# Expert tiles with rings of eight, and their results summed and normalized batch by batch inside the turns of linear attention

## The chip, the core and the metric

The kernel runs on one core of a Trainium2 chip. The metric is the device time of one execution in microseconds. TensorE (PE) multiplies matrices, VectorE (DVE) and ScalarE (ACT) work on 128 partitions, GpSimd (POOL) does small arithmetic and issues the indirect DMAs, SyncE (SP) issues the other DMAs. All engines run their own instruction lists and meet at semaphores.

## The reference, cut to what matters

Two post-norm decoder layers over 8 batches of 128 tokens with 256 features. Every layer has three blocks, and each is followed by `x = layernorm(x + block(x))`:

- A and B: softmax attention with 16 heads, then a cross attention with a context.
- C: a mixture of experts. A router takes the 8 best of 64 experts for each token, and the result is the sum of eight weighted expert outputs.
- D: linear attention with rotary embedding, elu features and a gate, in chunks of 64 tokens.
- E: windowed attention with ALiBi biases over tokens and context.
- F: a second mixture of experts with 8 experts, two per token, and a shared expert, computed densely.

The change lies in block C and in the step from C to D. In the reference, C is

```python
probs = softmax(x @ gate_weight.T)
routing_weights, selected = top_k(probs, 8)
routing_weights = routing_weights / routing_weights.sum(-1)
final = sum over the 8 selected experts e of weight_e * ((silu(gate_e) * up_e) @ down_e)
x = layernorm(x + final)
```

## The kernel before, in words

The 1024 x 8 pairs of token and expert are sorted by expert into 127 tiles of 128 rows (`NT`, the largest number that can occur; tiles behind the last used one run on the last expert's weights). DVE builds the lists: `tidx` (tokens of each tile), `eidx` (expert of each tile), `sidx` (where the eight results of each token lie).

**Expert tiles.** For tile i, POOL gathers 128 rows of 320 floats (features and the 64 combine weights) from `token_rows` in DRAM into `xg[i % 4]` (`tile_tokens`, line 2437). SP loads the expert's weights, 640 floats on each of 128 partitions, into `wraw[i % 4]` (`tile_weights`, line 400); it first waits until `down` of tile i-4 is done (`S_down`). PE transposes the rows (`x_T`, line 1185), multiplies by gate and up (`gate_up`, line 1195), transposes the hidden rows of the tile before (`h_T`, line 1204) and multiplies them by the down weights two tiles later (`down`, line 1211). ACT copies and applies silu (`x_copy`, `gate`, `y_copy`: lines 1630, 1637, 1644), DVE picks the token's weight, multiplies and copies (`slot_weights`, `hidden`, `h_copy`: lines 1878, 1887, 1895). The result goes from `yst[i % 4]` to `slot_rows` in DRAM (`tile_rows`, line 407, SP). On SP's list the order is weights of tile i+4, then result of tile i. After tile 8, SP issues all weights and constants of blocks D and E, some 3.5 MB (line 418).

**Results.** POOL waits until all results are stored, then gathers for each batch the eight result rows of every token, eight indirect DMAs for a batch, into `fin[b % 2]` (`token_slots`, line 2447). DVE adds them (`expert_sums`: lines 1916 to 1919, three additions in place and a last one into `zsb`). The layernorm of the first four batches is done for the four together: statistics on DVE, a power on POOL (`pool_roots`, line 2426), one Newton step and the normalization on DVE, transposes on PE (line 1231) and copies on ACT (line 1657). The other four batches are summed in turns 0 to 3 of block D and normalized together in turn 3; PE transposes them in turn 4 (`expert_x_T`, line 779).

**Turns of D.** A turn t takes batch t through the projections (PE lines 744 and 746), rotary (DVE lines 1929 to 1936) and exponentials, and earlier batches through the later steps: masks (line 1947), numerators (PE line 793), output and projection, residual and statistics (lines 1973, 1707, 1710), root on POOL (lines 2297 to 2302) and normalization (line 1987). The lists of all engines are written out in this order by hand. Block E begins with turn 9: `scores(0, 0)` (PE line 928) waits for `alibi_rows`, rows of constants that POOL loads by DMA (lines 2344, 2346) in turns 4 to 6, behind `pool_rstd` of batches 0 to 2.

**Biases of D.** `rows96` and `brow`, split into a high and a low part, are made by POOL between the last gather of tokens and the gathers of results (`pool_biases`, lines 2377 and 2379).

Of the kernel before, what the change touches and what calls it, by code (L numbers as in the profile page):

```python
# [11 lines left out]
I32 = mybir.dt.int32  # L12
# [27 lines left out]
NX = 4  # L40
ROUND = 12582912.0
KR = 100
# [6 lines left out]
def build(nc, a, out):  # L49

    ctx = ExitStack()
    with ctx:
# [166 lines left out]
        def hold(n, width):  # L219
            nonlocal at_  # L220
            out = [held[:, at_ + u * width:at_ + (u + 1) * width] for u in range(n)]
            at_ += n * width
            assert at_ <= held.shape[1]
            return out

        xg, yst = hold(NX, XC), hold(NX, D)
        xT2, sg2, h2, hT2 = hold(2, D), hold(2, I0), hold(2, I0), hold(2, P)
# [3 lines left out]
        fin = [held1[:, u * TOP0 * D:(u + 1) * TOP0 * D] for u in range(2)]  # L231
# [13 lines left out]
        USED = [16 * len(range(k, NT, NX)) for k in range(NX)]  # L245
# [35 lines left out]
        def loaded(eng, layer):  # L281

            eng.wait_ge(S(f"{layer}_loaded"), 16 * len(loads[layer]))

# [94 lines left out]
        def sp_sparse(sp):  # L379
# [14 lines left out]
            def tile_weights(i):  # L394

                expert = sp.value_load(eidx[0:1, i:i + 1], min_val=0, max_val=E0 - 1)
                if i >= NW:
                    sp.wait_ge(S("S_down"), i - NW + 1)
                    settle(sp)
                sp.dma_start(wraw[i % NW][:, 0:CW], a["C_w"][bass.ds(expert, 1)].rearrange("o p n -> p (o n)"))\  # L400
                  .then_inc(S(f"m_w{i % NW}"), 16)

            def tile_rows(i):
# [3 lines left out]
                sp.dma_start(slot_rows[i * P:(i + 1) * P, :], yst[i % NX]).then_inc(S(f"m_t{i % NX}"), 16)  # L407
# [324 lines left out]
        def pe_linear_cross(pe):  # L732
# [16 lines left out]
            def sums(b):  # L749
# [5 lines left out]
                if b == 3:  # L755
                    pe.wait_ge(S("xt"), nb("C", B + 1))
# [15 lines left out]
            def expert_x_T(b0):  # L772

                pe.wait_ge(S("xt"), nb("C", b0 + 1))
                for b in (b0, b0 + 1):
                    pe.wait_ge(S("xn"), nb("C", b + 1))
                    for c in range(C):
                        at_ = (b % 2) * D + c * P
                        mm = pe.transpose(ps[:, 2, at_:at_ + P], X[:, b, c * P:(c + 1) * P], ident[:, :])
                    mm.then_inc(S("xtr"), 1)  # L780
# [236 lines left out]
            pe.wait_ge(S("xt"), nb("C", 5))  # L1017
            pe.wait_ge(S("brow"), 2)
            for t in range(B + 1):
# [9 lines left out]
                if t == 4:  # L1029
                    expert_x_T(4)  # L1030
                if at(t) is not None:
                    if t == 4:
                        pe.wait_ge(S("xt"), nb("C", 7))
# [3 lines left out]
                if t == 4:  # L1037
                    expert_x_T(6)
# [108 lines left out]
        def pe_sparse(pe):  # L1147
# [40 lines left out]
            def gate_up(i):  # L1188

                pe.wait_ge(S(f"m_w{i % NW}"), 16 * (i // NW + 1))  # L1190
# [3 lines left out]
                for c in range(C):  # L1194
                    mm = pe.matmul(ps[:, 2 + i % 2, 0:2 * I0], xT2[i % 2][:, c * P:(c + 1) * P],  # L1195
                                   wraw[i % NW][:, c * 2 * I0:(c + 1) * 2 * I0], start=(c == 0), stop=(c == C - 1))
# [9 lines left out]
            def down(i):  # L1206
# [4 lines left out]
                pe.matmul(ps[:, 6 + i % 2, 0:D], hT2[i % 2][0:I0, :], wraw[i % NW][0:I0, C * 2 * I0:CW], start=True,  # L1211
# [12 lines left out]
            for b in range(4):  # L1224
                pe_keep_pace(pe, 0, 20)
            for b in range(4):
                pe.wait_ge(S("xn"), nb("C", b + 1))
                if b == 0:
                    pe.wait_ge(S("S_y"), NT)
                for c in range(C):  # L1230
                    mm = pe.transpose(ps[:, 2 * c, b * P:(b + 1) * P], X[:, b, c * P:(c + 1) * P], ident[:, :])
                mm.then_inc(S("xtr"), 1)
# [177 lines left out]
        def act_linear_cross(act):  # L1410
# [27 lines left out]
            def expert_x(b):  # L1438

                act.wait_ge(S("xtr"), nb("C", b + 2))  # L1440
                act.activation(XT[:, :, b * P:(b + 2) * P].rearrange("p c (n q) -> p c n q", n=2),
                               ps[:, 2, :].rearrange("p (n c q) -> p c n q", c=C, n=2), ACT.Copy)\
                   .then_inc(S("xt"), 2)
# [91 lines left out]
            for t in range(B + 1):  # L1535
# [7 lines left out]
                if t == 4:  # L1543
                    expert_x(4)
# [5 lines left out]
                if t == 4:  # L1550
                    expert_x(6)
# [71 lines left out]
        def act_sparse(act):  # L1623
# [15 lines left out]
            def y_copy(i):  # L1639

                act.wait_ge(S("S_down"), i + 1)
                if i >= NX:
                    act.wait_ge(S(f"m_t{i % NX}"), 16 * (i // NX))
                act.activation(yst[i % NX], ps[:, 6 + i % 2, 0:D], ACT.Copy).then_inc(S("S_y"), 1)  # L1644
# [10 lines left out]
            act.wait_ge(S("xtr"), nb("C", 4))  # L1655
            for c in range(C):
                act.activation(XT[:, c, 0:HALF], ps[:, 2 * c, :], ACT.Copy).then_inc(S("xt"), 2)
# [213 lines left out]
        def dve_sparse(dve):  # L1871
# [24 lines left out]

            dve.wait_ge(S("S_tables"), TABLE["expert_columns"])
            slot_weights(0)
            for s in range(NT + 1):
# [4 lines left out]
                if s < NT:  # L1904
                    hidden(s)

        def expert_sums(dve, b):

            def then(ins, n):

                ins.then_inc(S("S_tables"), 1)
                dve.wait_ge(S("S_tables"), TABLES + 3 * b + n)

            t = fin[b % 2]
            dve.wait_ge(S(f"S_x{b % 2}"), USED[b % 2] + 16 * TOP0 * (b // 2 + 1))
# [713 lines left out]
```

## Time and profile before

| | us |
|---|---|
| median of 3 runs | 1098.8 (1096.12 to 1101.08) |
| the profiled execution | 1097.69 |
| its span, first to last instruction | 1095.9 |
| expert tiles, first to last transposition and result | 222 to 611 |
| gathers of results | 613 to 702 |
| block D until the first scores of E | 671 to 761 |

Busy time in the span: PE 829.9 us (76%), DVE 544.7 (50%), ACT 435.0 (40%), POOL 324.4 (30%). The 16 DMA engines moved 121.05 MB. The busy share of an engine is a mean over stages of very different kinds; the expert tiles and the step into block D have to be read as stretches of their own. A row of the timeline names an engine, a line of the kernel, an operation and its buffers; what stands in brackets is the idle time of the engine in front of it and what ended it.

### The profile page before, as it was taken

The numbers are of one execution on the slowest core, as the hardware profiler recorded it, in microseconds if no ns is written. First come the engines' busy times: TensorE is split into PE (matmuls) and PEld (weight loads), VectorE is DVE, ScalarE is ACT, GpSimd is POOL, SyncE is SP. The second block draws the span as 40 slices with busy tenths as digits, with TensorE's granted clock in tenths as the row PEclk, the third lists the DMA queues.
The fourth block names the chain that finished last, engine by engine and source line by source line (L and its number), as shares of the span: only waits on it lengthen the run. The fifth ranks groups of instructions, "written<-read, shape, count | busy, mean of one in ns | idle before, by whom it ended". The sixth has DMA issues, their size and how long they took to land. (4 is left out here: it accounts for less than half of the span.)

```text
span 1095.9 us, 19301 instructions
## 1 busy us (share of the span) xinstructions
PE 829.9 (76%) x5734; PEld 633.4 (58%) x5734; DVE 544.7 (50%) x1870; ACT 435.0 (40%) x1033; POOL 324.4 (30%) x505
## 2 busy tenths in 40 slices
PE   6999997662665565766655805689999998999994
PEld 5788884351544454544444402356778786688883
DVE  3776786921222222222223124767888884555555
ACT  4778772031333233333222102123477775432231
POOL 1121222041233333233223476632100103344340
PEclk9999998887899999899888956889999999999997
DMA  6000000169688878788777332201111112375501
GB/s 222 2 2 2 2 21 30 49 175 255 188 226 221 228 214 223 209 230 223 188 182 173 110 105 77 68 6 27 41 31 38 34 25 74 62 166 120 112 20 39
DMA packets 73033, 121.05 MB, mean 110 GB/s; under 512 B 15337, under 2 KB 43797, under 8 KB 72798
## 3 DMA queue, kind: packets, MB, share of 16 engines
q1 hardware_dynamic: 63482, 90.46, 29.8%
q0 software_dynamic: 9456, 29.44, 11.4%
q8 instruction: 45, 0.74, 0.3%
q14 instruction: 50, 0.41, 0.1%
HBM read 95.51 MB, written 19.57 MB: 105 GB/s over the span
## 5 line engine op out<-in xcount | busy, mean ns | idle before, releaser
L1195 PE MATMUL ps<-wraw,held 128*128 128x192 f32 x508 | 127.1, 377 | 153.8 <-DMA wraw<-in_C_w 153.7
L2437 POOL DMA_INDIRECT held<-token_rows,f x127 | 120.3, 948 | 294.0 <-DVE held L1878 172.5
L1195 PEld LDWEIGHTS ps<-wraw,held 128*128 128x128 f32 x508 | 88.7, 209 | 181.7 <-DMA wraw<-in_C_w 181.5
L1895 DVE COPY held<-ps 96x128 f32<-96x128 f32 x127 | 36.5, 288 | 290.0 <-PE ps L1204 290.0
L1637 ACT ACTIVATE held<-ps 128x96 f32<-128x96 f32 x127 | 31.9, 251 | 222.4 <-PE ps L1195 222.4
L1142 PE MATMUL ps<-shared 128*128 128x512 f32 x408 | 100.3, 395 | 0.0
L2297 POOL TENSOR_SCALAR newton<-agg 128x1 f32<-128x1 f32 x32 | 7.1, 223 | 290.5 <-DVE agg L1710 290.4
L1142 PEld LDWEIGHTS ps<-shared 128*128 128x128 f32 x408 | 77.1, 190 | 17.8 <-issue 1.5
L1211 PE MATMUL ps<-wraw,held 96*128 96x256 f32 x254 | 82.9, 410 | 0.0
L2447 POOL DMA_INDIRECT held<-slot_rows,sidx x64 | 62.7, 979 | 33.5 <-issue 18.8
L1644 ACT ACTIVATE held<-ps 128x256 f32<-128x256 f32 x127 | 48.8, 384 | 45.0 <-PE ps L1211 45.0
L1630 ACT ACTIVATE held<-ps 128x256 f32<-128x256 f32 x127 | 48.1, 378 | 38.8 <-PE ps L1185 38.1
L2034 DVE CUSTOM_DVE_ANT_0 ps<-ps,c_smask_bf 128x256 f32<-128x256 f32 x128 | 52.0, 448 | 15.2 <-PE ps L933 15.2
L510 PE MATMUL ps<-c_ident_bf 128*128 128x512 bf16 x207 | 53.8, 401 | 2.1 <-DVE mcol L2028 1.0
L1185 PE MATMUL ps<-c_ident,held 128*128 128x128 f32 x254 | 52.6, 291 | 2.8 <-DMA held<-token_rows,f 2.8
L1672 ACT ACTIVATE shared<-pT 128x512 fp32r<-128x512 f32 x34 | 21.5, 633 | 73.1 <-DVE pT L2236 73.1
L1185 PEld LDWEIGHTS ps<-c_ident,held 128*128 128x128 f32 x254 | 38.6, 153 | 19.1 <-DMA held<-token_rows,f 3.5
L1726 DVE TENSOR_REDUCE mx<-ps 128x8 f32<-128x1024 f32 x32 | 39.0, 1220 | 21.2 <-PE ps L584 21.2
L2399 POOL CAST shared<-wraw 128x512 fp32r<-128x512 f32 (+1 forms) x34 | 23.8, 700 | 76.5 <-PE ps L1246 72.6
L1211 PEld LDWEIGHTS ps<-wraw,held 96*128 96x128 f32 x254 | 41.8, 207 | 5.9 <-DVE held L1895 0.3
L1246 PE MATMUL ps<-shared 128*128 128x512 f32 x136 | 42.4, 393 | 0.2 <-DVE al L2239 0.2
L2239 DVE TENSOR_TENSOR al<-pT,shared 128x512 fp32r<-128x512 f32 x34 | 30.4, 893 | 23.8 <-ACT shared L1672 23.8
(278 smaller groups left out, 1952.2 us busy)
## 6 DMA issues: line engine op xcount, KB each, us to landing
wraw<-in_C_w SPq DMA_DIRECT2D x127, 320.0 KB, 3.7
slot_rows<-held SPq DMA_DIRECT2D x127, 128.0 KB
kbd<-combine_F SPq DMA_DIRECT2D x15, 512.0 KB
wraw<-in_F_w SPq DMA_DIRECT2D x17, 384.0 KB, 6.9
kbd<-kbd SPq DMA_DIRECT2D x96, 32.0 KB, 1.9
held<-token_rows,f POOLq DMA_INDIRECT x127, 4.7
kT<-kbd SPq DMA_DIRECT2D x48, 32.0 KB, 1.8
c_ctx_t<-in_ctx_t SPq DMA_DIRECT2D x1, 1024.0 KB, 8.5
```

The costliest lines, as they stand in the source:

```text
L510: pe.matmul(ps[:, bank, :], ident16[:, :], bc(ident16[:, :], 1, 4), start=True, stop=True, skip_group_check=True)
L1142: mm = pe.matmul(GU[t][s], w[u][:, (c * 2 + s) * P:(c * 2 + s + 1) * P], xx[:, c, t * HALF:(t + 1) * HALF], start=(i == 0), stop=(i == 5))
L1185: mm = pe.transpose(ps[:, i % 2, c * P:(c + 1) * P], xg[i % NX][:, c * P:(c + 1) * P], ident[:, :])
L1195: mm = pe.matmul(ps[:, 2 + i % 2, 0:2 * I0], xT2[i % 2][:, c * P:(c + 1) * P], wraw[i % NW][:, c * 2 * I0:(c + 1) * 2 * I0], start=(c == 0 ...
L1211: pe.matmul(ps[:, 6 + i % 2, 0:D], hT2[i % 2][0:I0, :], wraw[i % NW][0:I0, C * 2 * I0:CW], start=True, stop=True).then_inc(S("S_down"), 1)
L1246: mm = pe.matmul(Y[:, 2 * m + t, :], w[u][:, (4 + m) * P:(5 + m) * P], x_[t][:, :], start=(first(x) and i == 0), stop=False, skip_group_ch ...
L1630: act.activation(xT2[i % 2], ps[:, i % 2, 0:D], ACT.Copy).then_inc(S("S_xt"), 1)
L1644: act.activation(yst[i % NX], ps[:, 6 + i % 2, 0:D], ACT.Copy).then_inc(S("S_y"), 1)
L1726: dve.reduce_max(mx[u][:, :], s3, AX.X).then_inc(S("mx"), 1)
L2034: top_ = dve.tensor_tensor_reduce(s_, s_, smask[1][:, :], 1.0, float(LOWEST), ALU.add, ALU.max, accum_out=m4[:, g0 + k % 3 - 1, 1, o:o + 1])
L2437: pool.indirect_dma_start(xg[i % NX], None, token_rows, bass.IndirectOffsetOnAxis(tidx[:, i:i + 1], 0))\
L2447: pool.indirect_dma_start(fin[b % 2][:, k * D:(k + 1) * D], None, slot_rows, bass.IndirectOffsetOnAxis(sidx[:, col:col + 1], 0))\
```

## The change

Rings of eight instead of four for the gathered tokens (`xg`) and for the expert weights (`cw`: the four `wraw` and four pieces of `held1`; their semaphores are those of earlier loads). Results keep a ring of four (`NY`). Small buffers move into `e[1]` and `f[1]`. The result rows get four buffers (`fin`: two in `held1`, two in `held0`). The sum, the statistics, the root (on DVE: a bit pattern as a first value and three Newton steps) and the normalization of a batch become one sequence of 17 DVE instructions; batch 0 is done before D, batch t+1 in turn t. PE transposes and ACT copies one batch in each turn. POOL no longer does roots of C, and the ALiBi rows are loaded in turns 7 to 9. The biases of D are made by DVE at tile 48. After the tiles PE issues 60 matmuls that keep it busy instead of 80.

```diff
-NX = 4
+NX = 8
+NY = 4
+NC = 8
+RSQRT = float(0x5f3759df)
...
+        hT2 = [f[1][:, u * P:(u + 1) * P] for u in range(2)]
+        cw = [w[:, 0:CW] for w in wraw] + [held1[:, u * CW:(u + 1) * CW] for u in range(NC - NW)]
...
-        fin = [held1[:, u * TOP0 * D:(u + 1) * TOP0 * D] for u in range(2)]
+        fin = [m[:, u * TOP0 * D:(u + 1) * TOP0 * D] for m in (held1, held0) for u in range(2)]
...
             def tile_weights(i):
...
-                if i >= NW:
-                    sp.wait_ge(S("S_down"), i - NW + 1)
+                if i >= NC:
+                    sp.wait_ge(S("S_down"), i - NC + 1)
                     settle(sp)
...
-            for i in range(NW):
+            for i in range(NC):
                 tile_weights(i)
             for i in range(NT):
-                if i + NW < NT:
-                    tile_weights(i + NW)
+                if i + NC < NT:
+                    tile_weights(i + NC)
                 tile_rows(i)
...
+            def expert_x_T(b):
+
+                pe.wait_ge(S("S_tables"), summed(b, "xn"))
...
+                for c in range(C):
+                    mm = pe.transpose(ps[:, 2, D + c * P:D + (c + 1) * P], X[:, b, c * P:(c + 1) * P], ident[:, :])
+                mm.then_inc(S("S_xtr"), 1)
...
+            expert_x_T(0)
             for t in range(B + 1):
...
                 if at(t) is not None:
-                    if t == 4:
-                        pe.wait_ge(S("xt"), nb("C", 7))
+                    pe.wait_ge(S("S_xt"), NT + t + 1)
                     project(t)
...
+                if at(t + 1) is not None:
+                    expert_x_T(t + 1)
...
-            for b in range(4):
-                pe_keep_pace(pe, 0, 20)
-            for b in range(4):
-                pe.wait_ge(S("xn"), nb("C", b + 1))
...
+            pe_keep_pace(pe, 0, 60)
...
             def y_copy(i):
...
-                if i >= NX:
-                    act.wait_ge(S(f"m_t{i % NX}"), 16 * (i // NX))
...
+                if i >= NY:
+                    act.wait_ge(S(f"m_t{i % NY}"), 16 * (i // NY))
...
+                if s == 48:
+                    biases()
 
         def expert_sums(dve, b):
...
+            t, v_, p_, t0 = fin[b % 4], *(newton8[:, n, b:b + 1] for n in (0, 1, 2))
+            dve.wait_ge(S(f"S_x{b % 4}"), GATHERED[b % 4] + 16 * TOP0 * (b // 4 + 1))
+            then(dve.tensor_tensor(t[:, 0:4 * D], t[:, 0:4 * D], t[:, 4 * D:8 * D], ALU.add), "half")
+            then(dve.tensor_tensor(t[:, 0:2 * D], t[:, 0:2 * D], t[:, 2 * D:4 * D], ALU.add), "quarter")
+            then(dve.tensor_tensor(t[:, 0:D], t[:, 0:D], X[:, b, :], ALU.add), "pair")
+            then(dve.tensor_tensor(t[:, 0:D], t[:, 0:D], t[:, D:2 * D], ALU.add), "z")
+            then(dve.bn_stats(stats8[:, b, :], t[:, 0:D]), "stats")
+            then(dve.bn_aggr(agg8[:, b, :], stats8[:, b, :]), "agg")
+            then(dve.tensor_scalar(v_, agg8[:, b, 1:2], EPS, None, ALU.add), "v")
+            then(dve.tensor_scalar(t0.bitcast(I32), v_.bitcast(I32), 1, None, ALU.logical_shift_right), "bits")
+            then(dve.tensor_scalar(p_.bitcast(I32), t0.bitcast(I32), -1.0, RSQRT, ALU.mult, ALU.add), "seed")
+            w_ = newton8[:, 4, b:b + 1]
+            then(dve.tensor_scalar(w_, v_, -0.5, None, ALU.mult), SUM["seed"] + 1)
+            for n in range(3):
+                then(dve.tensor_scalar(t0, p_, p_, w_, ALU.mult, ALU.mult), SUM["seed"] + 2 * n + 2)
+                q_, p_ = p_, (newton8[:, 3, b:b + 1], newton8[:, 1, b:b + 1], rstd8[:, b:b + 1])[n]
+                then(dve.scalar_tensor_tensor(p_, t0, 1.5, q_, ALU.add, ALU.mult), SUM["seed"] + 2 * n + 3)
+            dve.tensor_scalar(X[:, b, :], t[:, 0:D], agg8[:, b, 0:1], rstd8[:, b:b + 1], ALU.subtract, ALU.mult)\
+               .then_inc(S("S_tables"), 1)
...
-                if t < 4:
-                    expert_sums(dve, 4 + t)
-                if t == 3:
-                    variances(dve, "C", 1)
-                    roots(dve, "C", 1)
-                    four_normalized(dve, "C", 1)
+                if at(t + 1) is not None:
+                    expert_sums(dve, t + 1)
...
             for t in range(4, B + 4):
                 pool_rstd(pool, "D", t - 4, t % 2)
-                if t < 7:
-                    alibi_rows(t - 4)
+                if 7 <= t < 10:
+                    if t == 7:
+                        pool.wait_ge(S("S_tables"), summed(B - 1, "xn"))
+                        settle(pool)
+                    alibi_rows(t - 7)
...
             def token_slots(b):
 
-                if b >= 2:
-                    pool.wait_ge(S("z"), nb("C", b))
+                if b >= 4:
+                    pool.wait_ge(S("S_tables"), summed(b - 4, "xn"))
                     settle(pool)
...
-            for b in range(5):
+            for b in range(B):
                 token_slots(b)
-            pool.wait_ge(S("S_x0"), USED[0] + 16 * TOP0 * 3)
-            pool_roots(pool, "C", 0)
-            for b in range(5, B):
-                token_slots(b)
...
+            for k in range(4):
+                pool.wait_ge(S(f"S_x{k}"), GATHERED[k] + 16 * TOP0 * 2)
```

## Rows read from the trace of the kernel before

**Rows 1.** The page's part 2, DMA: busy tenths in 40 slices of the span.

```profile
DMA  6000000169688878788777332201111112375501
```

**Rows 2.** Who waited for whom: engine, line, awaited; us, times, longest.

```profile
PEld ps L1195 <- DMA wraw<-in_C_w: 181.5, 113, 17.2
POOL held L2437 <- DVE held L1878: 172.5, 97, 3.7
```

**Rows 3.** Windows of the tile stage, all instructions: busy us, PEclk, DMA share, GB/s.

```profile
222.00:520.00 298.00, 178.52 (x899) 139.98 (x899) 71.82 (x403) 93.15 (x301) 97.11 (x103) 0.93 0.80 219
520.00:611.00 91.00, 55.50 (x249) 43.30 (x250) 21.70 (x105) 25.51 (x82) 25.02 (x24) 0.87 0.72 179
490.00:520.00 30.00, 18.50 (x99) 14.36 (x99) 7.83 (x44) 9.95 (x33) 10.06 (x11) 1.00 0.85 220
```

**Rows 4.** The same two stretches, line 1195 alone (four matmuls a tile).

```profile
222.00:520.00 298.00, 97.63 (x400) 67.63 (x400) 0.93 0.80 219
520.00:611.00 91.00, 29.47 (x108) 21.07 (x108) 0.87 0.72 179
```

**Rows 5.** Timeline of the tiles: a weight load, and the matmul for it.

```profile
401.71 0.35 SPq L400 DMA_DIRECT2D wraw<-in_C_w  x1
...
405.06 0.92 PE L1195 MATMUL ps<-wraw,held 128*128 128x192 f32 x4 [1.22 <-DMA wraw<-in_C_w]
```

**Rows 6.** Windows of 4 us: PEclk, DMA share, GB/s.

```profile
16.00:20.00 4.00, 1.00 1.02 397
260.00:264.00 4.00, 0.65 1.05 321
472.00:476.00 4.00, 1.00 0.90 280
```

**Rows 7.** Timeline behind the loads of line 418, PE and SP.

```profile
268.29 0.34 SPq L400 DMA_DIRECT2D wraw<-in_C_w  x1
...
274.16 1.65 PE L1195 MATMUL ps<-wraw,held 128*128 128x192 f32 x4 [16.99 <-DMA wraw<-in_C_w]
```

**Rows 8.** Timeline of POOL, gathers of results.

```profile
613.27 0.99 POOL L2447 DMA_INDIRECT held<-slot_rows,sidx  x1 [10.68 <-DMA slot_rows<-held]
614.56 0.94 POOL L2447 DMA_INDIRECT held<-slot_rows,sidx  x1 [0.30 <-issue]
```

**Rows 9.** Timeline of DVE: sums, small instructions of the root, statistics.

```profile
624.80 1.23 DVE L1916 TENSOR_TENSOR held<-held 128x1024 f32<-128x1024 f32 x1 [15.43 <-DMA held<-slot_rows,sidx]
...
627.25 0.43 DVE L1919 TENSOR_TENSOR pT<-held 128x256 f32<-128x256 f32 x1
...
666.65 0.16 DVE L2208 TENSOR_TENSOR newton<-newton 128x4 f32<-128x4 f32 x1 [6.74 <-POOL newton L2426]
666.92 0.16 DVE L2210 SCALAR_TENSOR_TENSOR newton<-newton 128x4 f32<-128x4 f32 x1
...
714.41 0.43 DVE L1707 BATCH_NORM_STATS2 stats<-z 128x6 f32<-128x256 f32 x1
```

**Rows 10.** Timeline of block D: one turn on DVE; PE at batch 7 and at E.

```profile
734.18 0.69 DVE L1947 TENSOR_TENSOR oT<-ps,arena 128x512 f32<-128x512 f32 x1 [1.21 <-PE ps L767]
...
741.84 0.69 DVE L1947 TENSOR_TENSOR oT<-ps,arena 128x512 f32<-128x512 f32 x1 [1.21 <-PE ps L767]
...
745.70 0.48 PE L744 MATMUL ps<-shared 96*128 96x512 f32 x1
...
760.67 0.75 PE L928 MATMUL ps<-kT,shared 100*128 100x128 f32 x4
```

**Rows 11.** Timeline of POOL: root of batch 5, ALiBi loads; then their landing (DMA issues).

```profile
760.87 0.22 POOL L2297 TENSOR_SCALAR newton<-agg 128x1 f32<-128x1 f32 x1 [3.36 <-DVE agg L1710]
762.65 0.19 POOL L2302 TENSOR_TENSOR rstd<-newton 128x1 f32<-128x1 f32 x1
...
739.77 1.02 POOL L2346 DMA_DIRECT2D kT<-in_E_krow  x2
kT<-in_E_krow POOLq DMA_DIRECT2D x6, 6.0 KB, 2.8
```

More of the change, by code:

```diff
@@ L222, in hold @@
             at_ += n * width
-            assert at_ <= held.shape[1]
+            assert at_ <= held.shape[1], at_
             return out
-        xg, yst = hold(NX, XC), hold(NX, D)
-        xT2, sg2, h2, hT2 = hold(2, D), hold(2, I0), hold(2, I0), hold(2, P)
+        xg, yst = hold(NX, XC), hold(NY, D)
+        xT2, sg2, h2 = ([e[1][:, at_ + u * w:at_ + (u + 1) * w] for u in range(2)]
+                        for at_, w in ((0, D), (2 * D, I0), (2 * D + 2 * I0, I0)))
+        hT2 = [f[1][:, u * P:(u + 1) * P] for u in range(2)]
+        cw = [w[:, 0:CW] for w in wraw] + [held1[:, u * CW:(u + 1) * CW] for u in range(NC - NW)]
         picked, wcol = hold(2, E0), hold(1, NX)[0]
@@ L244, in build @@
         SUMS = {"counts": 1, "slots": 2, "ends": 3, "experts": 4}
-        USED = [16 * len(range(k, NT, NX)) for k in range(NX)]
+        GATHERED = [16 * len(range(k, NT, NX)) for k in range(NX)]
+        STORED = [16 * len(range(k, NT, NY)) for k in range(NY)]
+        WEIGHED = [16 * len(range(k, NT, NC)) for k in range(NC)]
         token_rows = nc.dram_tensor("token_rows", [T, XC], F32).ap()
@@ L283, in loaded, with weights_sem, weights_before, summed @@
             eng.wait_ge(S(f"{layer}_loaded"), 16 * len(loads[layer]))
+        def weights_sem(i):
+            k = i % NC
+            return S(f"m_w{k}") if k < NW else S(f"A{k - NW}_loaded")
+        def weights_before(i):
+            k = i % NC
+            return 0 if k < NW else 16 * len(loads[f"A{k - NW}"])
+        def summed(b, what):
+            return TABLES + SUM["xn"] * b + SUM.get(what, what)
         def settle(eng):
@@ L1210, in down @@
                     pe.wait_ge(S("S_y"), i - 1)
-                pe.matmul(ps[:, 6 + i % 2, 0:D], hT2[i % 2][0:I0, :], wraw[i % NW][0:I0, C * 2 * I0:CW], start=True,
+                pe.matmul(ps[:, 6 + i % 2, 0:D], hT2[i % 2][0:I0, :], cw[i % NC][0:I0, C * 2 * I0:CW], start=True,
                           stop=True).then_inc(S("S_down"), 1)
@@ L1542, in act_linear_cross @@
                     high_queries(0)
-                if t == 4:
-                    expert_x(4)
+                if at(t) is not None:
+                    expert_x(t)
                 if at(t) is not None:
@@ L1654, in act_sparse @@
                     y_copy(s - 2)
-            act.wait_ge(S("xtr"), nb("C", 4))
-            for c in range(C):
-                act.activation(XT[:, c, 0:HALF], ps[:, 2 * c, :], ACT.Copy).then_inc(S("xt"), 2)
+            act.sem_inc(S("xt"), B)
         def act_moe(act, L):
@@ L1895, in h_copy, with biases @@
                 dve.tensor_copy(hT2[i % 2][0:I0, :], ps[0:I0, 4 + i % 2, 0:P]).then_inc(S("S_ht"), 1)
+            def biases():
+                loaded(dve, "D")
+                dve.tensor_copy(rows96, braw[:, :]).then_inc(S("brow"), 1)
+                dve.wait_ge(S("brow"), 1)
+                dve.tensor_tensor(brow[32:33, :], braw[32:33, 0:5 * D], brow[32:33, :].bitcast(F32), ALU.subtract)\
+                   .then_inc(S("brow"), 1)
             dve.wait_ge(S("S_tables"), TABLE["expert_columns"])
@@ L2275, in _ @@
             dve_sparse(dve)
-            for b in range(4):
-                expert_sums(dve, b)
-            variances(dve, "C", 0)
-            roots(dve, "C", 0)
-            four_normalized(dve, "C", 0)
+            for name in ("z", "y", "xtr", "stats", "agg", "rstd", "xn"):
+                dve.sem_inc(S(name), B)
+            dve.sem_inc(S("newton"), 5 * B)
+            expert_sums(dve, 0)
             dve_linear_cross(dve)
```

85 lines of the change are left out of this document (24 added, 61 removed).

## The prediction

> **What bounds the kernel now.** I read the page's slices first, then the waits, then windows of the stretch that they point to. The DMA row stands at 7 to 8 tenths from slice 9 to slice 21, and nowhere else for long [rows 1]. These are the expert tiles, 389 us of a span of 1095.9 us. In the waits the largest sum there is the weight load of line 1195 on DMA, 113 waits and 181.5 us; the gathers on POOL wait for the buffers that line 1878 frees, 97 times [rows 2]. So PE waits for weights. But whether the weights come late because they are asked for late, or because the DMA engines can't bring them sooner, is what decides this change, and the waits don't tell.
>
> The windows do in part. From 222 to 520 us the DMA share is 0.80, and 100 tiles pass (400 matmuls, four a tile); from 520 to 611 it is 0.72, and 27 pass [rows 3, 4]. So there is a fifth to a quarter of DMA time unused while PE waits. A load is asked for when `down` of the tile four before is done; it was issued at 401.71 and its matmul began at 405.06, 3.35 us later, with 1.22 us of waiting [rows 5]. A ring of four lets a load be in flight for two tile steps at most, so the latency, not the throughput, sets the step. In an undisturbed window 11 tiles take 30 us, 2.73 us each, with PE at full clock and busy 18.50 us, 1.68 us a tile [rows 3]. PE is not the bound.
>
> One event stands apart: behind tile 8 SP issues all loads of D and E, the load for tile 13 is issued only at 268.29, and PE waits 16.99 us [rows 7].
>
> The profiled execution took 1097.69 us (span 1095.9 us and 1.8 around it); the median of the runs is 1098.8, so the sum below, made against 1097.7, holds for both within 0.1%.
>
> **Expert tiles, part by part.** DMA time that the stage needs: 298 us x 0.80 + 91 us x 0.72 = 238 + 66 = 304 us of all engines [rows 3], with the 3.5 MB of D and E in it (12.5 us at the 280 GB/s of the fastest window [rows 6]). The rest, 291 us, is 2.29 us a tile. With eight buffers six loads can be asked for ahead, the gathers too, and the waits of 172.5 us on POOL go. What is late next is the DMA engines themselves. How full can they be? In stretches with much queued the share reached 1.02 and 1.05 [rows 6]; the fastest window of the tiles that I read, 280 GB/s, has 0.90. The result ring stays at four, and this holds the fill below one: a result goes out on SP behind the load of the tile eight ahead, and ACT can't copy the result four tiles later before it has landed. With n loads in front of it, four steps must hold n x 2.29 us and a landing of about 3.35 us (that of a load, the nearest row [rows 5]); at a step of 2.41 us n is 2.7. That is more than the load and a half in flight now (3.35 us over a step of 2.73 us), less than six. I take a share of 0.95: 304 / 0.95 = 320 us. The first eight loads now lie ahead of the stage, four more than before: 1.3 MB, 5 us less. At its end some 6 us pass with no DMA wanted. Stage 321 us, **-68 us**. Bounds: 0.88 (just under that window) gives 345 + 1, -43 us; 1.08 (just over the fullest one) gives 281 + 1, -107 us.
>
> The long wait falls within this sum: six tiles are loaded when the loads of D and E go out, four more than now, so PE has work for about four steps more, and the DMA engines are busy meanwhile anyway.
>
> Edits at no cost here: the buffers' new places; `biases` on DVE at tile 48, a copy of 1408 columns and a row of 1280, about 3 us once (512-column instructions took 0.69 us on DVE [rows 10]), hidden by loads that run ahead; without that cover 3 us. On POOL the biases lay under the 10.68 us wait for the last store [rows 8], so taking them away there gains nothing. The 20 matmuls less after the tiles were beside the gathers.
>
> **Results and block D.** I count from the first gather of results to the first scores of E: now 760.67 - 613.27 = 147.4 us [rows 8, 10]. After: batch 0 has landed 11.5 us after the first gather (624.80 - 613.27), as now [rows 8, 9]. The chain on DVE: the four additions 624.80 to 627.68, 2.9 us; statistics, aggregate and the normalization at about 0.45 us each, the length of a 256-column instruction, 1.3 us; ten small ones at 0.27 us from start to start, 2.7 us [rows 9]. In all 6.9 us. The small ones are [128 x 1] and the row is [128 x 4]; bounds are their length alone, 0.16 us, and 0.46 us, the spacing of additions, so 5.8 to 8.8 us for the chain.
>
> A turn of D takes 741.84 - 734.18 = 7.66 us where no sums lie in it [rows 10]. The chain lies on the turn's path: project(t) waits for the normalized batch, rotary for project(t), and the next chain stands behind rotary on DVE. So a full turn is 7.66 + 6.9 = 14.6 us; turns 0 to 3 have no residual, statistics and normalization yet, some 1.4 us less, 13.2. Batch 7 is normalized at 11.5 + 6.9 + 4 x 13.2 + 3 x 14.6 = 114.8 us. The gathers are not what is late: at 1.29 us each [rows 8] a batch lands every 10.3 us. But POOL is: it issues all 64 gathers (83 us), waits for the landing and clears three tiles before it takes the root of D's batch 0, which DVE wants at the end of turn 4, at 18.4 + 52.8 + 14.6 = 85.8 us. Behind that wait stand all of DVE's turns. I take 3 us (0 to 8). Then 118 us, 3.5 us for transposes, copy and the first projection, and 15.0 us from there to E as now (760.67 - 745.70 [rows 10]).
>
> The ALiBi rows move from turns 4 to 6 to turns 7 to 9. The third load is now issued behind the root of D's batch 5, which began at 760.87 and ended at 762.84 [rows 11], and E's first scores, at 760.67 now, wait for it: 2.2 us root, 1.5 us for three issues at 0.51, 2.8 us landing [rows 11]: E begins 6.6 us later (5 to 9). Queued behind it on PE are the queries of batch 1, and for these SP's copies. Sum: 118 + 3.5 + 15 + 6.6 = 143.1, against 147.4: **-4 us**. With the bounds of chain, root and loads, -15 to +18; PE at half clock in the first turns is in the upper end.
>
> Forecast: 1097.7 - 68 - 4 = 1025.7, rounded with the execution's scatter to **1025 us**.
>
> **Rivals.**
> 1. *The DMA engines have no more to give in this mix.* For it: 0.85 is where the share stands when tiles pass undisturbed [rows 3], and loads, stores and gathers of three kinds of rows share each engine. Then the step stays 2.73 us, and only four tiles' worth of the long wait (11 us) and the 5 us of early loads go, and 4 in D: 1078 us. Against: PE's waits follow the issue of a load by its latency, and with a full queue the share did pass one.
> 2. *Transfers are faster than their share says once many are queued.* At 16 to 20 us they ran at 397 GB/s [rows 6]; a tile moves 320 + 160 + 128 KB = 0.62 MB, 1.57 us. Then the engines bind: 1.68 us of PE and about 0.1 of hand-over, 127 x 1.8 = 229 us, 13 for D and E: -147 us, 947 us in all. Against: that rate was seen for long rows alone, with no stores and gathers. The Trainium skill (DMA: Bandwidth & Descriptors, Specifications) gives some 358 GB/s of HBM for a core; by it a tile would take an estimated 1.74 us and end in the same place. No window of the tiles shows such a rate: 280 GB/s is the fastest shown [rows 6].
> 3. *Slower: results stand behind loads.* If six loads lie in front of each store, its round trip is 6 x 2.29 + 3.35 = 17 us, a ring of four passes a tile in 4.3 us, the stage takes 546 us, and the kernel 1251. It decides from the point where the round trip is over four of today's steps, 12.2 us, four loads. Against: DMA work for four tiles is 9.2 us, so a stage that slowed would drain the queue, and the loop settles near n = 2.7. The Trainium skill (DMA: Bandwidth & Descriptors, Queues, rings and completion order) has the rule behind it: on each DMA engine the descriptors of one queue are consumed in order. The trace agrees so far: the load issued behind those of D and E took 5.9 us until its matmul, not 3.35 [rows 5, 7].
>
> **How the numbers follow.** Forecast 0.77, rival 1 0.13, rival 2 0.05, rival 3 0.03, and 0.02 for the gains of the tiles eaten by D to within 0.5% (5.5 us, what a measurement can tell from no change). Faster 0.95, same 0.02, slower 0.03. The forecast's own range is 978 (share 1.08, D at its best) to 1066 (share 0.88, D at +10). To leave out no more than two in ten it reaches up to rival 1 and gives up a little of the lower end: 982 to 1078.
>
> **What would show it.** In the tiles: DMA share 0.92 to 1.0, step 2.3 to 2.5 us, waits of line 1195 under 60 us in sum, waits of ACT for stored results in their place. No wait of 17 us. In D: turns 13 to 15 us long, sum chains of 6 to 7.5 us on DVE, gathers in one row without a gap, a wait of DVE for POOL's root in turn 4, a wait of E's first scores for ALiBi rows. It would be wrong if the share stays at 0.83 with a full ring, if the rate goes over 300 GB/s, or if a turn is longer than 17 us.

## The result and the profile after

The changed kernel takes 978.5 us (median of four runs, 976.5 to 986.5) against 1097.5 for the kernel before: ratio 0.894, interval 0.887 to 0.902. The forecast was 1025 us, the range 982 to 1078. The direction was right and the forecast gain was too small: 119 us came where 72 were forecast. The profiled execution took 979.0 us (span 977.2), so a sum of differences of the two traces must give 118.7 us.

The page of the changed kernel, part 2 (DMA busy in tenths of 40 slices) and part 3 (queue: packets, MB, share of 16 engines' span):

```profile
DMA  7000000138999999999733310111111122665401
...
q1 hardware_dynamic: 63482, 90.46, 30.4%
q0 software_dynamic: 9456, 29.44, 11.7%
```

Where the row of before has 7 and 8 [rows 1], there are now nines. Packets and bytes are the same, and the span is an eighth shorter, yet the shares have hardly risen. So the engines spent less time on the same transfers. The windows say when (us, busy time of PE, PEld, DVE, ACT, POOL with counts, granted clock, DMA share, GB/s):

```profile
250.00:280.00 30.00, 17.31 (x88) 14.96 (x88) 7.42 (x40) 8.36 (x29) 9.04 (x10) 0.77 0.96 291
280.00:310.00 30.00, 26.07 (x153) 21.75 (x151) 13.38 (x68) 13.33 (x50) 16.06 (x17) 1.00 1.02 360
...
400.00:430.00 30.00, 20.52 (x99) 16.72 (x99) 8.58 (x44) 9.08 (x33) 10.87 (x12) 0.84 1.00 237
```

Nine matmul instructions make a tile. From 280 us on 17 tiles pass in 30 us, 1.76 us each, where 11 passed before [rows 3], at 360 GB/s. From 400 us on it is 11 tiles again, at 237 GB/s, although the share is still 1.00: a full share at two thirds of the rate. Both are in the experiments below. The waits (engine, line, awaited: us, times, longest), against [rows 2]:

```profile
ACT held L1653 <- DMA slot_rows<-held: 139.3, 101, 13.5
POOL held L2454 <- DVE held L1885: 91.0, 49, 13.4
...
PEld ps L1215 <- issue: 66.3, 53, 12.9
PE ps L1215 <- issue: 53.8, 40, 12.7
```

ScalarE now waits for stored results, as forecast. At the gate and up matmuls (line 1195 before, 1215 now) the waits of the weight loads (PEld) are down from 181.5 us to 66.3, but not gone: the profile names nothing that ended them ("issue"). In ny8 and weights6 below, where it does, the waits at this place are for weights, so here they probably are too. The span divides so: the tiles begin 3.6 us earlier (218.8 against 222.4), and from there to the first gather of results it is 271.5 us instead of 390.9, **-119.4**; from that gather to the first scores of E 151.7 instead of 147.4, **+4.3**; the rest is 335.2 us in both. Four of the ten runs of turns_only below were in a slower state of the chip, and their times and profile are left out.

### The profile page after: what moved, and what is told of

It is laid out like the page before. It is cut to its first block and busy times, and to the rows that moved or that the text cites. A ratio compares the mean times of both kernels' runs of the same rounds, so it can differ in the third digit from the quotient of the medians.

```text
span 977.2 us, 19319 instructions
## 1 busy us (share of the span) xinstructions
PE 811.5 (83%) x5713; PEld 627.1 (64%) x5714; DVE 566.8 (58%) x1944; ACT 424.3 (43%) x1037; POOL 319.0 (33%) x501
## 5 line engine op out<-in xcount | busy, mean ns | idle before, releaser
L1653 ACT ACTIVATE held<-ps 128x256 f32<-128x256 f32 x127 | 48.7, 383 | 148.8 <-DMA slot_rows<-held 139.3
L1215 PE MATMUL ps<-wraw,e 128*128 128x192 f32 x256 | 60.1, 361 | 36.7 <-issue 36.6
L1894 DVE SCALAR_TENSOR_TENSOR e<-e,held,ps 128x96 f32<-128x96 f32 x127 | 39.3, 309 | 86.5 <-ACT e L1646 85.8
L1162 PEld LDWEIGHTS ps<-shared 128*128 128x128 f32 x408 | 76.4, 188 | 17.5 <-issue 1.5
L1902 DVE COPY f<-ps 96x128 f32<-96x128 f32 x127 | 36.5, 287 | 78.0 <-PE ps L1224 78.0
L1215 PEld LDWEIGHTS ps<-wraw,e 128*128 128x128 f32 x256 | 44.6, 209 | 43.3 <-issue 42.5
L1215 PE MATMUL ps<-held,e 128*128 128x192 f32 x252 | 55.9, 346 | 17.9 <-issue 17.2
L1639 ACT ACTIVATE e<-ps 128x256 f32<-128x256 f32 x127 | 48.1, 379 | 40.1 <-PE ps L1205 40.0
L1215 PEld LDWEIGHTS ps<-held,e 128*128 128x128 f32 x252 | 41.0, 197 | 24.3 <-issue 23.8
L534 PE MATMUL ps<-c_ident_bf 128*128 128x512 bf16 x187 | 49.1, 402 | 2.0 <-DVE mcol L2056 1.0
```

The source lines that it names most:

```text
L534: pe.matmul(ps[:, bank, :], ident16[:, :], bc(ident16[:, :], 1, 4), start=True, stop=True, skip_group_check=True)
L1162: mm = pe.matmul(GU[t][s], w[u][:, (c * 2 + s) * P:(c * 2 + s + 1) * P], xx[:, c, t * HALF:(t + 1) * HALF], start=(i == 0), stop=(i == 5))
L1639: act.activation(xT2[i % 2], ps[:, i % 2, 0:D], ACT.Copy).then_inc(S("S_xt"), 1)
L1653: act.activation(yst[i % NY], ps[:, 6 + i % 2, 0:D], ACT.Copy).then_inc(S("S_y"), 1)
L1894: dve.scalar_tensor_tensor(h2[i % 2], sg2[i % 2], wcol[:, i % NX:i % NX + 1], ps[:, 2 + i % 2, I0:2 * I0], ALU.mult, ALU.mult).then_inc(S( ...
```

## The experiments

Times are medians; the ratio to the kernel before, taken among runs on the same chip, is what to compare. Its interval is 0.004 to 0.011 to either side.

| kernel | us | ratio | first gather of results, us | from there to E's scores, us |
|---|---|---|---|---|
| before | 1097.5 | 1 | 613.3 | 147.4 |
| changed | 978.5 | 0.894 | 490.3 | 151.7 |
| rings_only | 973.9 | 0.894 | 488.2 | 147.5 |
| turns_only | 1091.6 | 1.001 | - | - |
| weights4 | 1094.9 | 1.008 | 603.1 | 153.1 |
| weights5 | 1026.8 | 0.943 | 536.6 | 154.5 |
| weights6 | 991.6 | 0.913 | 498.0 | 154.6 |
| gathers4 | 982.9 | 0.901 | 492.1 | 154.7 |
| ny8 | 979.2 | 0.902 | 483.9 | 155.1 |
| spread_rows | 949.3 | 0.874 | 455.9 | 151.4 |
| spread_weights | 979.0 | 0.901 | 484.5 | 154.5 |
| four_spread | 1079.6 | 0.992 | 588.5 | 154.2 |
| paced | 971.6 | 0.889 | 495.1 | 142.6 |
| order | 973.5 | 0.893 | 483.7 | 147.7 |
| loads | 969.4 | 0.888 | 484.4 | 143.8 |
| best | 936.6 | 0.858 | 455.3 | 140.8 |
| best2 | 931.4 | 0.857 | 453.9 | 134.2 |

The first gather comes between 483.7 and 495.1 us in the eight kernels whose tiles differ in nothing that mattered, and the stretch behind it takes 151.4 to 155.1 us in the nine whose turns are those of the changed kernel; single profiles can't tell less than that.

### Which half, and which ring

```diff
# rings_only, on the kernel before
+NX = 8; NY = 4; NC = 8      # with the new places of weights and tile operands
# turns_only, on the changed kernel
-NX = 8; NC = 8
+NX = 4; NC = 4
```

> Only the rings of eight for weights and gathers (result ring four, tile operands moved as in the change) on the kernel before; sums, normalization and POOL's roots of the old step and the biases on POOL stay as before. Theory (all of the surplus is in the tiles: the DMA engines' time for a tile shrinks when more transfers are outstanding, from 304 us / 127 = about 2.4 us to about 1.8 us for the first 93 tiles): the first result gather comes about 120 us earlier than in the kernel before, the stretch of the old step C to D is unchanged, the time is 971 to 983 us. Rival (part of the 47 us that were not forecast comes from the sums within the turns or from the biases that left POOL): 1000 to 1030 us here.

> The changed kernel with both rings back at four: sums and normalization within the turns, roots on VectorE, biases in tile 48. Theory (the turns cost about 4 us from the first result gather to the scores of E, as the trace of the changed kernel has it, 151.7 against 147.4 us): tile stage as in the kernel before, time 1095 to 1106 us. The prediction's own term (-4 us) would give 1090 to 1095 us. Rival (the surplus is here): 1050 us or less.

The rings alone give 0.894, the turns alone 1.001. All of the gain is the rings'; the first gather moved by 125 us in rings_only, and the stretch behind it stayed (147.5). The rival that looked for the surplus in the turns is out. The time of turns_only can't tell 4 us more from 4 us less, since its interval is 0.997 to 1.005. The profiles speak against my -4 us: against rings_only the stretch is 4.2 us longer in the changed kernel, and 3.9 to 7.6 us in the eight others with its turns.

```diff
# weights4                    # gathers4
-NC = 8                       -NX = 8
+NC = 4                       +NX = 4
```

> The changed kernel with the weight ring at four, gathers at eight. Theory A (PE's wait for weights, 181.5 us in the kernel before, is what bound, and a deeper weight queue is what fills the engines): most of the gain is lost, 1070 to 1100 us, PE waits for weights again. Rival B (each outstanding byte counts alike: 320 KB weight loads and 160 KB gathers): a third of the gain stays, about 1060 us. Rival C (the gathers' depth is what counts): 980 to 1000 us.

> The changed kernel with the gather ring at four, weights at eight. Theory A: nearly all of the gain stays, 978 to 990 us. Rival B: two thirds of the gain, about 1015 us. Rival C: 1070 to 1100 us, with tiles waiting for gathered rows.

Theory A holds: with weights at four nothing is left of the gain (1.008), with gathers at four nearly all stays (0.901). So the gathers' ring was not what bound, and neither were the biases, which rings_only leaves on POOL.

### How a ring's depth becomes time

```diff
# weights6                    # weights5
-NC = 8                       -NC = 8
+NC = 6                       +NC = 5
```

> The changed kernel with a weight ring of six. Theory (a ring of four is a loop: a load may start when its buffer's last matmul has run, and four tiles at 2.8 us make 11.2 us from one load into a buffer to the next; a ring of six spreads the same loop over six tiles, 1.87 us, and the engines can do 1.76): 1.8 to 1.95 us a tile from 280 to 400 us, share 0.95 or more, time 980 to 1000 us. Rival (the engines' work is 2.29 us a tile, as the prediction had it): 2.3 us a tile, about 1025 us. Rival (rate grows in proportion to the loads outstanding): half of the gain, about 1035 us.

> The changed kernel with a weight ring of five. Theory V (a buffer is freed by the down matmul two steps after its tile's first matmul, so n buffers give only n-2 loads in flight; one round is 1.7 us from a tile's first matmul to the freed buffer's load and then the landing, 3.7 us at ring four: 5.4/2 = 2.7 us a tile there, as seen): with three in flight and a landing of 4.2 to 4.8 us, 1.97 to 2.17 us a tile from 310 to 400 us, about 1010 to 1030 us in all, and the queue's time for a packet between 88 ns (ring four) and 71 ns (rings six and eight). Rival U (the loop is n tiles long, 11.2 us): 2.24 us a tile, 1035 to 1050 us. Rival (a fixed 2.29 us a tile): 2.3 us or more.

Six buffers give four fifths of the gain (0.913), five half (0.943); the rival of a fixed 2.29 us a tile is out. A load and its use, in the kernel before (start, us, engine, line; in brackets the wait ahead):

```profile
331.16 0.92 PE L1195 MATMUL ps<-wraw,held 128*128 128x192 f32 x4 [1.54 <-DMA wraw<-in_C_w]
332.03 0.60 PE L1211 MATMUL ps<-wraw,held 96*128 96x256 f32 x2
334.21 0.92 PE L1195 MATMUL ps<-wraw,held 128*128 128x192 f32 x4 [1.36 <-DMA wraw<-in_C_w]
...
336.22 0.92 PE L1195 MATMUL ps<-wraw,held 128*128 128x192 f32 x4 [0.33 <-DMA wraw<-in_C_w]
```

```profile
332.86 0.34 SPq L400 DMA_DIRECT2D wraw<-in_C_w  x1
```

The `down` of 332.03 frees a buffer, SP asks for the next load at 332.86, and that load is used at 336.22, two tiles after the matmul of 331.16. The round is 1.70 us (331.16 to 332.86) and 3.36 us to its use: 5.06 us for two tiles here, 5.6 on the mean of 2.80 (80 us over the 28.6 tiles counted below). This is the two steps of the prediction: with n buffers a load is asked for n - 2 tiles ahead. With five, the load of 330.70 us feeds the matmul of 335.83 (5.13 us), so (1.7 + 5.1)/3 = 2.27 us a tile at that place, and 2.22 is the measured mean. But that load landed later than most. The loads of weights5 from 310 to 390 us (number, KB, median us to landing):

```profile
wraw<-in_C_w SPq DMA_DIRECT2D x29, 320.0 KB, 3.9
held<-in_C_w SPq DMA_DIRECT2D x7, 320.0 KB, 5.4
```

With 4.2 us, the mean over these loads, theory V gives (1.7 + 4.2)/3 = 1.97 us, and the measured 2.22 lies above its 1.97 to 2.17. Rival U names 2.24. The time does not decide either: 1026.8 us is V's 1010 to 1030, but 0.943 of 1097.5 is 1035, where U's range begins. So it is shown that the depth of the weight ring sets the step up to six buffers; which of the two formulas gives the step is not shown.

From 310 to 390 us, one row of the windows for each kernel (before, weights5, weights6, changed):

```profile
310.00:390.00 80.00, 49.15 (x257) 38.04 (x255) 20.73 (x116) 26.34 (x87) 26.45 (x28) 0.98 0.80 218
```

```profile
310.00:390.00 80.00, 61.01 (x324) 49.39 (x324) 27.97 (x146) 33.03 (x109) 33.93 (x36) 0.96 0.91 278
```

```profile
310.00:390.00 80.00, 70.35 (x401) 57.73 (x401) 33.66 (x178) 40.03 (x132) 41.47 (x44) 1.00 1.00 347
```

```profile
310.00:390.00 80.00, 71.02 (x411) 58.83 (x409) 37.95 (x183) 36.25 (x135) 43.29 (x46) 1.00 1.02 350
```

A ninth of PE's count is tiles: 28.6, 36.0, 44.6, 45.7. Share times 80 us over tiles is the engines' time for a tile: **2.24, 2.02, 1.79 and 1.79 us**. The bytes of a tile are the same in all four. So a share of 0.80 did not mean that a fifth was free: it meant that each transfer was in the engines longer. The queue of loads and stores, q1, shows it for one packet (before, then changed; queue: packets, MB, share of 16 engines' 80 us):

```profile
q1 hardware_dynamic: 8040, 12.79, 54.9%
q0 software_dynamic: 1333, 4.56, 24.4%
```

```profile
q1 hardware_dynamic: 12874, 20.47, 72.1%
q0 software_dynamic: 2169, 7.42, 29.0%
```

0.549 x 16 x 80 us / 8040 = 87 ns a packet before, 72 ns now, 78 with five buffers, 71 with six. The gathers' queue, q0, falls in the same way, from 234 to 171 ns a packet, and to 180 ns in gathers4, whose gathers have a ring of four as before.

```diff
# ny8: eight buffers for results, in a tile that is free then
-NY = 4
+NY = 8
```

> The changed kernel with a ring of eight for the results too. Theory (with eight loads the DMA engines are the bound from 280 to 400 us, share 1.02; ScalarE's 139 us of waits for stored results are the place where that shows, not a cause): 1.7 to 1.8 us a tile stays there, the wait moves to another engine (weights at PE or rows at VectorE), the time is within 5 us of the changed kernel. Rival (the result ring of four binds): 1.45 to 1.6 us a tile, 15 to 30 us less.

0.902, no faster. ScalarE's wait for stores is gone, and the waits at the gate and up matmuls are as long as in the changed kernel, 39.4 + 24.1 = 63.5 us for weights in the old and the new buffers:

```profile
PEld ps L1226 <- DMA wraw<-in_C_w: 39.4, 25, 15.4
PEld ps L1226 <- DMA held<-in_C_w: 24.1, 27, 3.8
```

So the result ring of four sets nothing, and theory D holds against its rival. That the DMA engines alone are the bound is not shown. From 280 to 370 us the share is 1.02, but PE is busy 78.4 of these 90 us in the changed kernel and 81.0 in spread_weights below, with 454 and 475 matmuls, and no run here settles which of the two sets the step.

### Why the last 34 tiles are slow

The reference's routing fills 93 tiles with these inputs; 34 of 127 hold no token, and the fall at 400 us is at tile 93. Lanes without a token gather row 0, and tiles without tokens load the last expert's weights.

```diff
# spread_rows: lanes without a token gather row p of lane p
-tidx = sum(hot * token)
+s = sum(hot * (token + 1));  tidx = s - 1 where s > 0, else lane
# spread_weights
-eidx = min(ended, 63)
+eidx = ended where ended < 64, else tile - 64
```

> The changed kernel, but lanes of tiles that hold no token gather 128 different rows instead of all row 0 (31 per cent of the lanes of the 93 used tiles, all lanes of the 34 unused tiles at the end). Theory G (the last 34 tiles take 2.73 us each instead of 1.76 because all their gathers read one row): they fall to about 1.8 us, 30 us less, and the used tiles gain a little. Rival H (because all 34 load the same expert's weights): no change. Rival K (neither: their stores or PE's clock): no change.

> The changed kernel, but each unused tile loads another expert's weights instead of all those of the last expert; the gathers stay on row 0. Theory G: no change, the last 34 tiles stay at 2.7 us. Rival H: they fall to about 1.8 us, 30 us less. Both in part: 10 to 20 us each.

Theory G holds for the last tiles and H falls: 0.874 against 0.901. That the used tiles gain too is not shown: from 280 to 370 us 474 matmuls pass with spread rows, and 454 to 475 in the seven kernels of the same depth without them and with the same loads behind tile 8. The last tiles with spread rows (windows; then the queues from 400 to 450 us):

```profile
400.00:430.00 30.00, 26.97 (x156) 22.45 (x157) 13.77 (x70) 13.84 (x51) 16.06 (x17) 1.00 1.02 369
```

```profile
q0 software_dynamic: 1156, 3.94, 21.1%
```

and the gathers of the changed kernel, 404 to 464 us:

```profile
q0 software_dynamic: 1102, 3.74, 41.6%
```

0.416 x 16 x 60 us / 1102 = 362 ns a packet where all read one row, 146 ns where they don't. With the rows spread the tiles take 1.73 us there too. Loading the same 320 KB again and again costs nothing measurable.

> The changed kernel with rings of four and the spread rows. Theory V (at ring four the landing of the weights sets the step, and the engines have room): the used tiles stay at 2.5 to 2.8 us although the gathers take less engine time, the last 34 fall from about 3 us to the same, 5 to 25 us less than with rings of four alone. Rival (engine time is work that must be paid, so that what the gathers save comes back): the used tiles fall to 2.3 us or less, 45 us or more less.

This is the same edit with rings of four. Its used tiles stay at 2.73 us (99 matmuls in 30 us), the last 34 come down to that too, and it gains 1% (0.992 against 1.001 in turns_only):

```profile
310.00:340.00 30.00, 18.49 (x99) 14.37 (x99) 7.85 (x44) 10.06 (x34) 10.39 (x11) 1.00 0.84 235
```

As theory V has it, engine time that is saved where the landing of the weights sets the step buys nothing there.

### The turns of D, and two loose ends

In the changed kernel, the ways into turns 4 and 5 on VectorE, and into turn 4 on TensorE:

```profile
572.01 0.69 DVE L1957 TENSOR_TENSOR e<-ps,arena 128x512 f32<-128x512 f32 x1 [3.91 <-PE ps L770]
...
588.15 0.69 DVE L1957 TENSOR_TENSOR e<-ps,arena 128x512 f32<-128x512 f32 x1 [3.92 <-PE ps L770]
```

```profile
564.57 0.69 PE L802 MATMUL ps<-c_ident,c_x_rows 128*128 128x128 f32 x2 [3.92 <-DVE c_x_rows L1948]
...
568.36 3.62 PE L770 MATMUL ps<-arena,c_x_t 128*128 128x512 f32 x4
```

PE waits 3.92 us for the chain, then runs project at the lower clock, 1.2 of 2.4 GHz (four matmuls in 3.62 us, 1.88 when it is warm), and VectorE waits 3.9 us for that. The granted clock of turns 4 and 5 is 0.73 and 0.69 on the mean.

```diff
# paced: ahead of TensorE's wait for the next batch
+if at(t - 5) is not None: wait for D's batch t - 5 ("xt")
+pe_keep_pace(pe, 7, 12)
# order: masks inside the chain, transposes ahead of project
 then(... t[:, D:2 * D] ...), "z")
+linear_masks(b - 2)
 then(dve.bn_stats(...
...
+expert_x_T(t)
 pe.wait_ge(S("S_xt"), NT + t + 1)
```

> The changed kernel with twelve idle matmuls of 128x512 on TensorE in every turn of linear attention ahead of its wait for the normalized batch (about 5 us at half clock, 2.6 at full). Theory P (the turns grew from 13.4 to 16.5 us because TensorE, after 4 to 5 us of waiting for the chain, runs project at half clock, granted 0.69 to 0.77, while VectorE waits 4 us for it): the clock of these turns rises to 0.95 or more, project takes 1.5 to 2 us less, turns of 14 to 14.6 us, 6 to 12 us less in all. Rival Q (the order of the loop sets it: chain, masks, numerators, project, one after the other on two engines): the clock rises but the time changes by less than 4 us.

> The changed kernel with two things moved inside a turn: VectorE's masks of the batch before stand between the four sums and the normalization of the next batch instead of behind the whole chain, and TensorE's transposes of the next expert result stand right ahead of its projection instead of at the end of the turn before. Theory Q (VectorE and TensorE wait for each other once in a turn, 4 to 5 us each, because numerators come behind the chain): VectorE's wait for project falls from 4 us to under 1, turns fall towards VectorE's busy time of 11.3 us, 20 to 28 us less. Theory P (half clock): TensorE still waits in each turn and stays at half clock, 0 to 8 us less.

Paced: in the profiles the stretch falls from 151.7 to 142.6 us, 9.1 less, inside theory P's 6 to 12 and below all nine kernels with the old turns. In the ratios the gain, 0.894 to 0.889, is inside the intervals. The clock rises less evenly than P wanted (0.75 to 1.00), and turn 2 grew from 15.0 to 16.1 us. A warm turn in its windows:

```profile
589.50:603.10 13.60, 11.04 (x68) 5.97 (x67) 11.29 (x32) 3.02 (x8) 1.71 (x6) 1.00 0.00 1
```

13.6 us instead of 16.5 for the same turn. Order: the stretch is 4.0 us shorter, not the 20 to 28 of theory Q. Its turns are 13.4 to 13.7 us until turn 4, which takes 18.7:

```profile
573.04 0.41 DVE L2016 TENSOR_SCALAR c_x_rows<-z,agg,rstd 128x256 f32<-128x256 f32 x1 [2.27 <-POOL rstd L2326]
```

The quicker loop runs into the wait for POOL's root that I had forecast for the change itself, and PE, which transposes that batch ahead of the expert's, waits 5.83 us there (2.83 a turn later, where the root is in time). Theory Q falls at its price.

```diff
# loads
-if i == 8: all loads of D and E
+if 8 <= i < 8 + len(later): load later[i - 8]
-if 7 <= t < 10: ... alibi_rows(t - 7)
+if t == 6: wait for the last normalized batch; alibi_rows(0), (1), (2)
```

> The changed kernel with the ALiBi rows issued behind the last normalized expert batch, all three together, and the loads for the next two layers issued one to a tile from tile 8 on instead of all behind tile 8. If the rows are what delays the first scores (6.90 us of wait): that wait goes, 4 to 7 us less, next late is VectorE's or ScalarE's work for the scores. If the 12.66 us wait of TensorE at 264 us is SyncE's issue time (16 us for the block): another 8 to 12 us less; if it is the DMA engines' work for these bytes (share 0.96 there): under 4 us less.

The wait for ALiBi rows is gone, and the stretch is 7.9 us shorter. The hole behind tile 8 is gone too (the longest wait there is 2.4 us, it was 12.66), and from 250 to 280 us the engines move 374 GB/s instead of 291:

```profile
250.00:280.00 30.00, 21.07 (x121) 17.07 (x119) 10.62 (x53) 10.55 (x41) 12.46 (x14) 1.00 1.05 374
```

But the first gather comes at 484.4 us, no earlier than in ny8 (483.9), which has the hole. From 250 to 310 us both pass 252 matmuls (241 in the changed kernel): in loads the bytes for D and E now take engine time from the tiles behind 280 us, 131 matmuls there instead of 153. So the 8 to 12 us of the reading as issue time did not show; that as DMA work, under 4 us, fits. Whether the hole is worth a few us is below what these profiles tell.

> The changed kernel with the spread rows, the moved masks and transposes, the early ALiBi rows and the loads one to a tile, all together. If each is worth alone what it is worth here: 30 us for the rows, the sum of the two runs before for the others, 905 to 930 us. If they cover each other: 930 to 945 us.

> The changed kernel with the spread rows, the idle matmuls in the turns, the early ALiBi rows and the loads one to a tile; masks and transposes stay where the change has them. If the order of the turn and the idle matmuls repair the same wait, this is within 5 us of the version with the moved masks (937 us). If the moved masks brought VectorE's wait for POOL's root into the loop (2.27 us in a turn) and the idle matmuls don't: 925 to 932 us.

Both beat the changed kernel: 0.858 and 0.857. Idle matmuls and no new order make the stretch 134.2 us, the new order 140.8, in one profile each; the ratios of the two kernels are equal within their intervals, so the time doesn't settle whether both repair the same wait. In the profiles the gains add: 490.3 - 453.9 = 36 us in the tiles (34 with spread_rows alone), 151.7 - 134.2 = 17.5 behind them (9.1 and 7.9 with paced and loads alone). In the ratios it is 0.894 to 0.857, some 41 us.

## Why the prediction was wrong, step by step

1. **The step that failed: DMA time that the stage needs, 304 us, 2.29 us a tile.** I took share times time [rows 3] as work that any fill must pay, so that the gain could come from the idle fifth alone. The engines' time for a tile was 1.79 us with weight rings of six and eight. The fill itself came near the 0.95 that I took (0.96 to 1.02), though the result ring did not hold it below one; 1.79 at 1.02 is the 1.76 us of the windows, where 2.41 was forecast. The stage is then 93 x 1.76 + 34 x 2.73 us and the long wait of 12.66, 269 of the measured 271.5. My own rows spoke against a fixed work: rate over share is 219/0.80 = 274 GB/s over the tiles [rows 3], but 311 in the window at 0.90 and 389 in the fullest one [rows 6]. The prediction also named 280 GB/s the fastest rate of the tiles, where the same rows show 321 in them, with the loads of D and E. Its own sign of being wrong, a rate over 300 GB/s, came. The lower end of the forecast's own range, 978, lies at the measured time by luck: it asks for a share of 1.08 and for D at its best, and neither came.
2. "The latency, not the throughput, sets the step", at ring four: shown by weights4, weights5 and four_spread. That a load is asked for two steps ahead is in the rows of the load and its use.
3. **Rival 2 had the mechanism for the used tiles, at 0.05.** It said 1.8 us a tile and 947 us; its argument was the 397 GB/s of [rows 6]. The kernel missed that by the last 34 tiles: 34 x (2.73 - 1.76) = 33 us. spread_rows, which mends these, takes 949.3. Its bound was PE, at 1.68 us and a hand-over; PE was busy 1.55 us a tile (71.02 us over 45.7), and whether PE or the full DMA engines set the 1.76 is open. By the Trainium skill (DMA: Bandwidth & Descriptors, Specifications), 358 GB/s of HBM a core, I had 1.74 us a tile; the tiles reached 350 to 360 and 369 with spread rows, so the figure is near, but no ceiling here: 369 lies 3% over it, and the 397 of [rows 6] 11%.
4. Rival 1 (no more to give, 1078) had a share of 0.85 as its reason, and fell with step 1. Rival 3 (stores behind loads): ScalarE does wait 139 us for stores, but ny8 shows that this sets nothing.
5. The unused tiles: [rows 3] showed 0.72 and 179 GB/s from 520 us on. I gave no reason for it and carried it into the sum as work.
6. The long wait, 16.99 us, became 12.66, not the mostly absorbed one that I forecast: SP still issues from 241.2 to 257.4 us. What it costs with full engines is below what the runs tell.

```profile
264.08 1.62 PE L1215 MATMUL ps<-wraw,e 128*128 128x192 f32 x4 [12.66 <-issue]
```

7. D, -4 us forecast, +4.3 measured. Chain 6.25 us (6.9 forecast). POOL's stall: 3 forecast, none came, since the turns were slower. ALiBi: 6.6 forecast, 6.90 measured. **The term that missed is the rest of a turn, 7.66 us**: taken from a turn that ran at full clock (granted 1.00 from 734.2 to 749 us, which holds the turn of [rows 10]). Without the chain the turns took 7.2 us at first and 10.2 in turn 5, 13.4 to 16.5 with it, where 13.2 and 14.6 were forecast, and turn 6, with first work of E in it, took 19.3: the sign of a turn longer than 17 us came too. Batch 7 was normalized 122.7 us after the first gather instead of 118, and from there to E, ALiBi aside, it was 22.1 us instead of 18.5. paced, which gives part of the clock back, takes 9.1 us out; its turn at full clock, 13.6 us, is 7.35 without the chain.

These forecasts stood: gathers in one row without a gap, no gain from the biases, and ScalarE's waits for stores; the waits at line 1195 fell, but at 66.3 us not under the 60 forecast.

## What to carry to other kernels

Before calling an engine's spare share a limit on the gain, ask whether its busy time per transfer is a constant: compare it in windows of different queue depth, and price the full queue both by share times time and by the best rate seen: here these gave 2.29 and 1.57 us a tile, and 1.76 came. Count how far ahead a ring asks for its loads from the rows (issue to use), since buffers held by later stages don't count. Look for padding that reads one address: it cost 1% of the time with rings of four, 3% with eight.

## What the runs showed of the hardware that I had not expected

- A DMA queue's time for the same packets fell as loads were asked for further ahead: 87, 78, 71 and 72 ns with weight rings of four, five, six and eight. These ask two, three, four and six tiles ahead; by the median landing over the step, an estimate, some 1.3, 1.9, 3 and 3.6 loads were on their way at a time. Why is open: whether a packet's time holds a wait that overlaps was not tried.
- Gathers of one row from all lanes took 362 ns a packet, of 128 rows 146 ns, and the weight loads beside them landed after 12.2 us instead of about 5.
- The granted clock fell to 0.69 to 0.77 in turns with waits of 4 to 5 us; twelve idle matmuls a turn brought some turns to 1.00 and left others at 0.75 to 0.84.
